# Splitting TensorE's first filler products over the arrival of the keys, and adding three between units

## The chip, the cores and the metric
One Trainium2 chip, all 8 of its cores. Every core runs the same program on its own 256 of the 2048 tokens (2 sequences of 1024; 4 cores to a sequence). The metric is the device time in microseconds of the slowest core. Before the change it is 129.35 us, the median of 3 runs (129.09 to 129.54).

## The reference
One "sandwich" layer in float32, width 128:

```python
x = x + _layernorm(attention(_layernorm(x)))      # 16 heads of 64, one shared key/value head, a null key in front
x = x + _layernorm(moe(_layernorm(x)))            # 8 gated experts, top 2, and a shared SwiGLU
```

In the attention, `kv = x @ Wkv` serves as keys and values of all heads, a learned null row stands ahead of it, the mask is causal, and the softmax is over all keys. The tokens of a core are every fourth one of its sequence, so that all cores see the causal mask alike. Only the attention's start bears on this change: the layer norm of the 1024 keys' tokens, their turning, the products for keys and queries, and the row maxima of the first heads.

## The kernel before, in words
**Start.** SyncE issues all loads in one queue (lines 434 to 439). The tokens of the keys come first, in three parts: tiles 0 and 1, tiles 2 and 3, tiles 4 to 7 (`KEYS_AT_A_TIME`), each with a semaphore of its own (`keys_loaded[0..2]`). Then come the identity and small weights (`wide_sb`), the query weights, the masks. VectorE takes the statistics of each part as it comes (`statistics`, line 1267), then the scales, and with ScalarE normalizes the eight tiles (lines 1288 and 609). VectorE's order is: statistics of parts one, two and three, then the scales of the first half; so the first normalized tile waits for the third part.

**TensorE's order.** All of it is written out by hand. It begins with products whose result nobody reads: `keep_warm(WARM[0], ...)` at line 955 multiplies a constant bf16 tile of 128x128 by itself, repeated to 512 columns, 24 times, into a bank of `misc`. They wait only for two constants set by GpSimd. Then eight transposes turn the normalized tiles (line 960), the keys' products run (line 965, three per half, high and low parts of the split float32 numbers), the first quad's queries (line 779), three more such filler products (`WARM[1]`, line 979), and the 14 maximum units of the first quad of heads (`maximum_unit`, line 794).

**Units.** There are four quads of heads. For each a unit multiplies 128 query columns by up to 512 keys into a bank of `misc`, and VectorE takes the row maximum (lines 1188 and 1192). `misc` has three banks (`MB = 3`), so `take` makes a unit wait until VectorE has read the one three uses earlier. In the first quad the units run alone, with nothing but small steps between them: the query correction behind unit 2 (line 986), transposes of the values in front of unit 6 (lines 993 and 995, behind unit 5), the turning of the maxima behind unit 6 (line 802), and `score(0)` behind unit 9 (lines 837, 841 and 865), which is the first to write `scores[:, 0, :, :]` since the tokens' transposes were read from it. In the later quads units stand between score steps and products with the values, so TensorE is closely filled.

**After that** the four quads run through scores, exponentials and weighted values, then the projection, the two norms, the gating, and the experts' products. None of it is touched.

The first lines of the tensor block:

```python
            pe.wait_ge(eps_ready, 1)
            keep_warm(WARM[0], misc[:, MB - 1, :])

            pe.wait_ge(wide_loaded, 16)
            for t in range(KB):
                pe.wait_ge(norm_act if NORM_ENGINE[t] == "act" else norm_done, NORM_NO[t])
                mm = pe.transpose(scores[:, 0, t * P // CH, t * P % CH:t * P % CH + P], xn[:, t, :], ident)
```

Of the kernel before, what the change touches and what calls it, by code (L numbers as in the profile page):

```python
# [61 lines left out]
def sandwich_layer(nc, x_own, x_keys, wq, wide_f, wide_b, wout, w_up, sw2, w2, select, out):  # L62
# [24 lines left out]
    PIECES = pieces_of_hidden(E, HID, SHID)  # L87
    NPC = len(PIECES)
    SHARED = [i for i, (_, _, gate) in enumerate(PIECES) if gate is None]
    gated = {i: n for n, i in enumerate(i for i in range(NPC) if i not in SHARED)}  # L90
    GATES = select.shape[1]
# [26 lines left out]
    def total(parts):  # L118
        return sum(QH * (t1 - t0) for _, t0, t1 in parts)
# [32 lines left out]
    for g in range(KB):  # L152
        seen = P * (g + 1) + 2
        n = -(-seen // CH)
# [10 lines left out]
    MB = 3  # L165
    FIRST_FILL = {1: ["max"] * 3, 2: ["max"] * 5, 3: ["max"] * 5 + ["q"], 4: ["max"] * 1, 5: ["mt"]}

    WARM = (24, 3, 3, 8)
    FILL = {0: ["max"] * 4, 1: ["max"] * 4 + ["q"], 2: ["max"] * 5, 3: ["max", "den", "mt"], 4: []}

    def fill_of(q):
# [38 lines left out]
    with ExitStack() as ctx:  # L210
# [3 lines left out]
        def sem(name):  # L214
            return ctx.enter_context(nc.semaphore(name))
# [58 lines left out]
        keys_pieces = keys_both[:].rearrange("p i n -> p (i n)")[:, 0:2 * N].rearrange("p (i d) -> p i d", d=D)  # L274
        BEHIND = min(NPC - 1, early_pieces.shape[1] - NPC)
        assert BEHIND + keys_pieces.shape[1] >= NPC and all(rows == P for _, rows, _ in PIECES[:-1])

        def down_low_part(i0, i1):
# [11 lines left out]
        scores = ctx.enter_context(nc.psum_tensor("scores", [P, 2, 2, CH], F32))  # L290
        o_ps = ctx.enter_context(nc.psum_tensor("o_ps", [P, CH], F32))
        misc = ctx.enter_context(nc.psum_tensor("misc", [P, MB, CH], F32))

        own_loaded, keys_loaded = sem("own_loaded"), [sem(f"keys_loaded{n}") for n in range(len(KEYS_AT_A_TIME))]
# [52 lines left out]
        def query_bank(q):  # L347
            return misc[:, use_no["q", q, 0] % MB, :] if q else scores[:, 1, 0, :]

        def queries_of(part, q, odd):  # L350

            return part[:, q % QB, :].rearrange("p (g r a n) -> p r a g n", g=KB, r=2, n=GQ)[:, odd]
# [5 lines left out]
        def pairs_of(bank):  # L358

            return bank.rearrange("p (a g n) -> p a g n", a=QH // 2, g=KB)  # L360
# [395 lines left out]
        def _(pe):  # L756
# [27 lines left out]
            def maximum_unit(q, i):  # L784
                g, c0, n, _, _ = units[i]
                queries_now = q_split[:, q % QB, :] if q else q_hi[:, 0, :]
                if i == 0:

                    pe.wait_ge(q_low if q else q_high, 2 * (q + 1))
                if q == 0:  # L790

                    pe.wait_ge(kv_high, 2 if c0 + n <= CH else 3)
                bank = take(("max", q, i))
                mm = pe.matmul(bank[:, 0:n], queries_now[:, g * P:(g + 1) * P], k_hi[:, c0:c0 + n], start=True,  # L794
                               stop=True)
                mm.then_inc(unit_filled, 1)

            def turn_maxima(q, half=1):

                pe.wait_ge(m_ready, q + half + 1)  # L800
                bank = take(("mt", q, half))
                pe.matmul(bank[DH:DH + KB, 0:P], m_all[:], ident, start=True, stop=True).then_inc(mt_filled, 1)
# [143 lines left out]
            def keep_warm(n, bank):  # L946

                some = key_scale[:].bitcast(BF16)
                for _ in range(n):
                    pe.matmul(bank.rearrange("p (j n) -> p j n", j=CH // P), some,  # L950
                              some.unsqueeze(1).broadcast_to([P, CH // P, P]), start=True, stop=True,
                              skip_group_check=True)

            pe.wait_ge(eps_ready, 1)
            keep_warm(WARM[0], misc[:, MB - 1, :])

            pe.wait_ge(wide_loaded, 16)
            for t in range(KB):
# [5 lines left out]
            def keys_of(h, weights, tokens, first=False, last=False):  # L964
                return pe.matmul(KV_BANKS[h], weights[:], tokens[:, h * CH:(h + 1) * CH], start=first, stop=last)
# [12 lines left out]
            keys_of(1, wkv_hi, xk_lo, last=True).then_inc(kv_filled, 1)  # L978
            keep_warm(WARM[1], misc[:, MB - 1, :])
            for i in range(U):  # L980
                maximum_unit(0, i)
                if i == 2:

                    pe.wait_ge(minus_ready, 1)
                    for odd in range(2):
                        mm = pe.matmul(pairs_of(query_bank(0)),
                                       minus_ident[:, (1 - odd) * DH:(1 - odd) * DH + P],
                                       queries_of(q_hi, 0, odd), start=False, stop=True, skip_group_check=True)
                    mm.then_inc(q_left, 1)
                if i == HALF_UNITS:  # L990

                    pe.wait_ge(kv_copied, 3)
                    pe.transpose(V_BANKS[1], kf[:, P:N + 1:P], ident[0:DH, 0:DH])
                    for kb in range(KB):
                        mm = pe.transpose(V_BANKS[0][:, kb * DH:(kb + 1) * DH], kf[:, kb * P:(kb + 1) * P],
                                          ident[0:DH, 0:DH])
                    mm.then_inc(v_turned, 1)
                if i == TURN_AT - 1:
                    turn_maxima(0, 0)
                if i == FIRST_AT[0]:  # L1000
                    score(0)
                elif i == FIRST_AT[1]:
                    pe.wait_ge(v_copied, 2)
                    score(1)
# [59 lines left out]
            def turn_tokens(t):  # L1064
                pe.wait_ge(norm_done, len(tiles_of("dve")) + t + 1)
                pe.transpose(TURN_BANKS[t], xn[:, t, :], ident).then_inc(turned, 1)

            keep_warm(WARM[2], scores[:, 0, 1, :])
            turn_tokens(0)
            keep_warm(WARM[3], scores[:, 0, 1, :])  # L1070

# [430 lines left out]
```

## Time and profile before

| what | value |
|---|---|
| median of 3 runs, slowest core | 129.35 us (129.09 to 129.54) |
| the profiled execution's own time | 130.24 us |
| its span on the slowest core (core 2) | 128.4 us |
| spans of the eight cores | 124.8 to 128.4 us |
| granted TensorE clock, mean of a core | 0.976 to 1.000 |
| busy share on core 2: TensorE, VectorE, ScalarE, GpSimd | 91%, 71%, 60%, 62% |

The span runs from the first to the last instruction of a core in one profiled execution; its own time (130.24) also has what lies around the span. Times of rows are microseconds from the span's start of the core named. "PE" is a matmul, "PEld" the load of its weights, which overlaps others; the ends of matmuls are modelled, so consecutive ones overlap in the rows. In brackets stands the idle time ahead of an instruction and what ended it. "PEclk" is the granted share of TensorE's full clock of 2.4 GHz; it reads 1.00 at the very start as well, where nothing is recorded of it.

### The profile page before, as it was taken

The page shows a single profiled execution, that of the slowest core. Times are in us where ns is not written, and L with a number is a line of the kernel's source. Part 1 is how long each engine was busy: PE and PEld are TensorE (multiplying, and loading weights), DVE is VectorE, ACT ScalarE, POOL GpSimd, SP SyncE. Part 2 cuts the span into 40 slices and gives each one's busy share as a digit, 9 for nine tenths or more (in the row PEclk, how much of TensorE's full clock was granted, in tenths as well). Part 3 has the DMA queues.
Part 4 walks back from the last instruction along what each step waited for, and adds up shares of the span by engine and source line. Part 5 has one row for each costly group of instructions (what it writes and reads, how often), then busy time and mean ns, then how long its engine had stood idle before and what let it go on. Part 6 is the DMA issues. An engine that isn't in the chain of part 4 may idle for free.

```text
span 128.4 us, 2343 instructions; the slowest of 8 cores (124.8 to 128.4 us)
## 1 busy us (share of the span) xinstructions
PE 116.6 (91%) x788; PEld 83.7 (65%) x788; DVE 90.9 (71%) x251; ACT 77.4 (60%) x166; POOL 79.9 (62%) x82
## 2 busy tenths in 40 slices
PE   6966999999887999999999999999989999999970
PEld 2324846677563676546654566779479999988950
DVE  5539278877878476875656995766548588999923
ACT  4017497756366848215866335065759799965581
POOL 6003574098998489991889809239190599957800
PEclk9999599999999999999999999999999999999999
DMA  3889999827204160030000000000000000000001
GB/s 75 145 251 276 202 229 316 239 37 226 82 0 120 20 190 0 0 84 0 0 5 0 0 0 0 8 0 0 0 5 0 0 0 0 5 3 0 0 0 41
DMA packets 6703, 8.21 MB, mean 64 GB/s; under 512 B 412, under 2 KB 5596, under 8 KB 6692
## 3 DMA queue, kind: packets, MB, share of 16 engines
q1 hardware_dynamic: 6692, 8.07, 25.0%
q8 instruction: 6, 0.10, 0.3%
q14 instruction: 5, 0.04, 0.1%
HBM read 7.15 MB, written 0.13 MB: 57 GB/s over the span
## 4 chain that ended last, share of the span: by engine, by line
PE 58%; POOL 11%; DVE 10%; issue 7%; DMA 5%; ACT 4%; POOLq 1%; SPq 1%; DVEq 0%
POOL probs L545 11%; PE o_ps L893 11%; PE misc L794 8%; PE scores L841 7%; PE scores L837 6%; DMA xk_sb<-x_keys 5%; PE scores L1098 4%; PE misc L893 3%; PE misc L808 2%; DVE misc L1188 2%; PE misc L779 2%; DVE q_hi L1213 2%; PE misc L941 2%; PE scores L865 2%; PE scores L950 1%
## 5 line engine op out<-in xcount | busy, mean ns | idle before, releaser
L419 POOL TENSOR_TENSOR psums<-psums,probs 128x512 f32<-128x512 f32 (+6 forms) x27 | 29.9, 1106 | 11.1 <-ACT probs L669 5.0
L669 ACT ACTIVATE probs<-scores 128x512 f32<-128x512 f32 (+3 forms) x20 | 15.2, 767 | 13.2 <-PE scores L865 7.3
L545 POOL TENSOR_TENSOR probs<-probs,comb_wide 128x256 f32<-128x256 f32 x22 | 18.5, 872 | 6.6 <-ACT comb_wide L740 4.5
L1188 DVE CUSTOM_DVE_ANT_0 misc<-misc,wideb_sb 128x258 f32<-128x258 f32 (+2 forms) x32 | 14.6, 470 | 9.5 <-PE misc L794 9.4
L480 POOL TENSOR_TENSOR wu_lo<-wu_raw,wu_hi 128x752 fp32r<-128x752 f32 x8 | 14.3, 1787 | 3.4 <-ACT wu_hi L584 3.4
L837 PE MATMUL scores<-q_split,keys_both 128*128 128x512 f32 (+3 forms) x48 | 15.9, 363 | 0.0
L841 PE MATMUL scores<-q_hi,keys_both 128*128 128x512 f32 (+3 forms) x48 | 15.1, 354 | 0.7 <-DVE q_hi L1213 0.6
L1404 DVE TENSOR_TENSOR q_split<-probs,q_hi 128x256 fp32r<-128x256 f32 (+1 forms) x24 | 14.9, 642 | 1.2 <-ACT q_hi L728 1.2
L1192 DVE TENSOR_REDUCE m_part<-misc 128x1 f32<-128x384 f32 (+2 forms) x24 | 12.9, 552 | 0.8 <-PE misc L794 0.7
L794 PE MATMUL misc<-keys_both,q_split 128*128 128x258 f32 (+5 forms) x42 | 11.6, 361 | 0.6 <-DVE m_part L1188 0.6
L893 PE MATMUL o_ps<-probs,v_sb 128*64 128x256 f32 (+6 forms) x108 | 12.0, 352 | 0.0
L728 ACT ACTIVATE q_hi<-probs 128x256 fp32r<-128x256 f32 (+1 forms) x24 | 9.6, 417 | 3.0 <-POOL probs L545 3.0
L662 ACT ACTIVATE psums<-scores 128x512 f32<-128x512 f32 (+1 forms) x6 | 4.4, 740 | 11.1 <-PE scores L865 7.2
L841 PEld LDWEIGHTS scores<-q_hi,keys_both 128*128 128x128 f32 x48 | 8.9, 188 | 3.0 <-issue 1.6
L1098 PE MATMUL scores<-xo_hi,wu_hi 128*128 128x256 f32 (+1 forms) x46 | 9.6, 290 | 0.8 <-DVE probs L1398 0.4
L1398 DVE TENSOR_TENSOR probs<-xk_sb,scores 128x256 f32<-128x256 f32 (+1 forms) x23 | 9.2, 410 | 1.4 <-ACT xk_sb L717 1.4
L837 PEld LDWEIGHTS scores<-q_split,keys_both 128*128 128x128 f32 x48 | 8.6, 188 | 1.9 <-issue 0.8
L893 PEld LDWEIGHTS o_ps<-probs,v_sb 128*64 128x64 f32 x108 | 6.5, 136 | 4.7 <-issue 2.9
L794 PEld LDWEIGHTS misc<-keys_both,q_split 128*128 128x128 f32 x42 | 6.6, 189 | 4.3 <-issue 2.4
L950 PE MATMUL misc<-key_scale 128*128 128x512 bf16 x27 | 8.5, 482 | 1.0 <-POOL eps_sb L469 1.0
L717 ACT ACTIVATE xk_sb<-scores 128x256 f32<-128x256 f32 (+1 forms) x23 | 8.6, 381 | 1.1 <-DVE probs L1398 0.8
L1098 PE MATMUL scores<-xo_hi,wu_lo 128*128 128x256 f32 (+1 forms) x46 | 9.1, 279 | 0.0
(195 smaller groups left out, 263.6 us busy)
## 6 DMA issues: line engine op xcount, KB each, us to landing
wu_raw<-w_up SPq DMA_DIRECT2D x8, 376.0 KB, 6.2
q_hi<-q_split SPq DMA_DIRECT2D x3, 256.0 KB, 4.8
wout_sb<-wout SPq DMA_DIRECT2D x1, 512.0 KB, 9.9
heads_out<-select SPq DMA_DIRECT2D x1, 504.0 KB
psums<-wq SPq DMA_DIRECT2D x1, 384.0 KB, 7.1
xk_sb<-x_keys SPq DMA_DIRECT2D x2, 128.0 KB, 3.0
xk_sb<-x_keys SPq DMA_DIRECT2D x1, 256.0 KB, 6.8
wideb_sb<-wide_b SPq DMA_DIRECT2D x1, 168.5 KB, 6.5
```

The source lines that it names most:

```text
L419: eng.tensor_tensor(acc, acc, probs[:, step_no[s] % NPB, off:off + w], ALU.add).then_inc(summed, 1)
L480: pool.tensor_tensor(wu_lo[:, :, chunk(c)], wu_raw[:, c % NRAW, :, :], wu_hi[:, :, chunk(c)].bitcast(F32), ALU.subtract).then_inc(up_low, 1)
L545: pool.tensor_tensor(hidden[0:rows, i % NH, :], hidden[0:rows, i % NH, :], comb_wide[0:rows, gate, :], ALU.mult).then_inc(scaled, 1)
L669: done = act.activation(probs[:, step_no[s] % NPB, 0:total(parts) - first], step_cols(s)[:, first:total(parts)], ACT.Exp)
L794: mm = pe.matmul(bank[:, 0:n], queries_now[:, g * P:(g + 1) * P], k_hi[:, c0:c0 + n], start=True, stop=True)
L837: pe.matmul(dst, k_hi[:, kb * P:(kb + 1) * P], q_split[:, q % QB, cols], start=first, stop=False, skip_group_check=True)
L841: return pe.matmul(dst, k_lo[:, kb * P:(kb + 1) * P], q_hi[:, par, cols], start=False, stop=True, skip_group_check=True)
L893: mm = pe.matmul(bank[odd * DH:(odd + 1) * DH, dst], v_sb[:, kb, :], parity_of(src, odd), start=kb == 0 and (t0 == 0 or q == QUADS - 1), s ...
L1098: mm = pe.matmul(up_bank(i)[0:rows, m, :], weights[:, m, c0:c0 + rows], tokens[:], start=m == 0 and weights is wu_hi and tokens is xo_hi, ...
L1188: dve.tensor_tensor_reduce(out=bank, in0=bank, in1=maskn[:, 3 * P + 2 - n:], scale=1.0, scalar=LOWEST, op0=ALU.add, op1=ALU.max, accum_out ...
L1192: dve.tensor_reduce(part, bank, AX_X, ALU.max).then_inc(unit_max, 1)
L1404: dve.tensor_tensor(hidden_lo[0:rows, i % NHS, :], hidden[0:rows, i % NH, :], hidden_hi[0:rows, i % NHS, :].bitcast(F32), ALU.subtract).th ...
```

## The change
The block of 24 first products becomes 16, followed by 0 behind the first part of the keys, 4 behind the second and 8 behind the third (28 in all). TensorE waits on the three loads' semaphores for it. In the first quad one more such product stands behind each of the units 4, 7 and 8, into `scores[:, 0, 1, :]`. `keep_warm` itself is unchanged.

```diff
-    WARM = (24, 3, 3, 8)
+    WARM = (16, 3, 3, 8)
+    WARM_LOADED, WARM_UNITS = (0, 4, 8), (4, 7, 8)
...
             keep_warm(WARM[0], misc[:, MB - 1, :])
+            for loaded, n in zip(keys_loaded, WARM_LOADED):
+                pe.wait_ge(loaded, 16)
+                keep_warm(n, misc[:, MB - 1, :])
...
                     mm.then_inc(q_left, 1)
+                if i in WARM_UNITS:
+                    keep_warm(1, scores[:, 0, 1, :])
                 if i == HALF_UNITS:
```

## Rows read from the trace of the kernel before

**Rows 1.** The page of core 2: the chain that ended last, by engine.
```profile
...
PE 58%; POOL 11%; DVE 10%; issue 7%; DMA 5%; ACT 4%; POOLq 1%; SPq 1%; DVEq 0%
```

**Rows 2.** The list of cores: span and mean granted TensorE clock.
```profile
...
core 2: 128.4 us, clock 0.987
...
core 4: 124.8 us, clock 0.998
core 5: 127.0 us, clock 0.987
core 6: 128.0 us, clock 0.976
core 7: 124.9 us, clock 0.992
```

**Rows 3.** Timeline of core 2, 0 to 17 us: start, duration, engine, what.
```profile
...
0.97 7.65 PE L950 MATMUL misc<-key_scale 128*128 128x512 bf16 x24 [0.97 <-POOL eps_sb L469]
...
4.87 0.49 DVE L1267 BATCH_NORM_STATS2 stats<-xk_sb 128x6 f32<-128x128 f32 x2 [0.63 <-DMA xk_sb<-x_keys]
...
5.22 0.15 PEld L950 LDWEIGHTS misc<-key_scale 128*128 128x128 bf16 x1 [0.28 <-issue]
...
5.64 2.48 PEld L950 LDWEIGHTS misc<-key_scale 128*128 128x128 bf16 x12 [0.28 <-issue]
...
8.58 0.87 DVE L1267 BATCH_NORM_STATS2 stats<-xk_sb 128x6 f32<-128x128 f32 x4 [2.81 <-DMA xk_sb<-x_keys]
...
10.40 0.75 PE L960 MATMUL scores<-wide_sb,xn 128*128 128x128 f32 x4 [1.77 <-DVE xn L1288]
...
12.47 0.76 PE L965 MATMUL scores<-early,wkv_hi 128*128 128x512 f32 x1
...
16.92 0.68 PE L794 MATMUL misc<-keys_both,q_hi 128*128 128x130 f32 x3
```

**Rows 4.** Slices of core 2: busy time of each engine, granted clock (PEclk), DMA.
```profile
6.00:8.00 2.00, 2.00 (x11) 0.88 (x9) 0.00 (x0) 0.10 (x1) 0.00 (x0) 1.00 0.68 146
...
12.00:14.00 2.00, 2.00 (x7) 1.45 (x8) 1.47 (x3) 1.84 (x5) 0.81 (x2) 0.62 1.01 239
14.00:16.00 2.00, 2.00 (x10) 1.81 (x8) 0.00 (x0) 0.60 (x1) 1.74 (x1) 0.53 1.01 199
```

**Rows 5.** Core 6: one slice and, below it, its TensorE timeline.
```profile
20.00:22.00 2.00, 2.00 (x8) 1.63 (x7) 1.16 (x3) 0.00 (x0) 0.00 (x0) 0.50 1.08 307
...
9.63 0.75 PE L960 MATMUL scores<-wide_sb,xn 128*128 128x128 f32 x4 [0.98 <-DVE xn L1288]
...
11.70 0.47 PE L965 MATMUL scores<-early,wkv_hi 128*128 128x512 f32 x1
```

**Rows 6.** Core 4: TensorE timeline.
```profile
...
8.00 0.60 PE L960 MATMUL scores<-wide_sb,xn 128*128 128x128 f32 x4
...
10.19 0.47 PE L965 MATMUL scores<-early,wkv_hi 128*128 128x512 f32 x1
```

**Rows 7.** Core 7: TensorE timeline.
```profile
...
9.02 1.20 PE L960 MATMUL scores<-wide_sb,xn 128*128 128x128 f32 x8
10.39 0.47 PE L965 MATMUL scores<-early,wkv_hi 128*128 128x512 f32 x1 [0.18 <-ACT early L570]
...
13.41 0.67 PE L794 MATMUL misc<-keys_both,q_hi 128*128 128x130 f32 x3
```

**Rows 8.** Timeline of core 2, weight loads of units in the first quad.
```profile
...
18.25 0.19 PEld L794 LDWEIGHTS misc<-keys_both,q_hi 128*128 128x128 f32 x1 [0.20 <-issue]
...
18.77 0.19 PEld L794 LDWEIGHTS misc<-keys_both,q_hi 128*128 128x128 f32 x1 [0.33 <-issue]
...
20.43 0.19 PEld L794 LDWEIGHTS misc<-keys_both,q_hi 128*128 128x128 f32 x1 [0.22 <-issue]
...
20.83 0.19 PEld L794 LDWEIGHTS misc<-keys_both,q_hi 128*128 128x128 f32 x1 [0.22 <-issue]
...
21.55 0.19 PEld L794 LDWEIGHTS misc<-keys_both,q_hi 128*128 128x128 f32 x1 [0.53 <-issue]
```

## The prediction

> **What bounds the kernel now.** The chain that ended last comes first: TensorE holds 58% of it, the next engine 11% [rows 1]. The list of cores comes second, as the time is that of the slowest of eight: cores 4 and 7 end near 124.8 us, cores 2, 5 and 6 at 128.4, 127.0 and 128.0, and these three have the lowest mean granted TensorE clocks (0.987, 0.987, 0.976) [rows 2]. Every core does the same amount of work, yet the five are spread over 3.6 us. Two things make the spread, both in the first 23 us.
>
> The first is when the keys come. On core 2 VectorE starts on the third part of the keys at 8.58 us, having waited 2.81 for the transfer, and the transposes of the normalized keys start at 10.40 [rows 3]; on cores 4 and 7 they start at 8.00 and 9.02 [rows 6, 7]. The first key product (line 965) starts at 12.47 on core 2, at 11.70 on core 6, at 10.19 and 10.39 on cores 4 and 7 [rows 3, 5, 6, 7].
>
> The second is TensorE's clock. On core 2 the 24 first products are in flight from 0.97 to 8.62 us; then TensorE stands still for 1.77 us until the transposes [rows 3]. After that the granted clock drops: 0.62 in the slice from 12 to 14 us, 0.53 from 14 to 16, where 6 to 8 us had 1.00 [rows 4]. At the lower level (1.2 GHz) a product of 512 columns takes 0.42 us (5.22 to 5.64), at the upper (2.4 GHz) 12 of them have their weights loaded within 2.48 us, 0.216 each [rows 3]. Core 6 has a shorter stop, 0.98 us, and loses its clock later: 0.50 in the slice from 20 to 22 us, behind the sparse maximum units of the first quad [rows 5].
>
> What a fall costs is read by aligning cores at the first key product. From there to the first unit (line 794) core 2 takes 16.92 - 12.47 = 4.45 us, core 7 takes 13.41 - 10.39 = 3.02 [rows 3, 7]: 1.43 us lost. They are not made up: from the first key product to the end core 2 needs 128.4 - 12.47 = 115.9 us, core 4 124.8 - 10.19 = 114.6 and core 7 114.5 [rows 2, 3, 6, 7]. Core 6 needs 128.0 - 11.70 = 116.3, so its later fall costs 1.7 [rows 2, 5].
>
> **The first products.** Before: 24 in one block. After: 16, then none behind the first part of the keys, 4 behind the second, 8 behind the third; four more in all. On core 2 the clock comes up at 5.64 with 11 products done, so the 16 end at 5.64 + 5 x 0.216 = 6.7 us and the 4 at 7.6; the second part was there at 4.87 [rows 3]. The last 8 wait for the third part: 8.58 + 8 x 0.216 = 10.3 us. The transposes' input is ready at 10.40 as before, since no DMA is issued elsewhere and neither VectorE nor ScalarE waits for a product of this block. So on the latest core the eight are hidden with 0.1 us to spare, and the standstill of 1.77 us becomes one of about 1.0 before the third part and 0.1 behind the products. Behind the waiting engine stand only the transposes, which need the same keys, so the added waits hold up nothing else. With products up to 0.1 us ahead of the transposes I expect no fall at 12 us: worth 1.43 us on core 2.
>
> On cores whose keys are early the four extra products do cost. Core 7 starts transposing at 9.02; with 28 products, if the 24 are what holds it, it starts at 9.02 + 4 x 0.216 = 9.9, its first key product slides from 10.39 to 11.3, and it ends at 124.9 + 0.9 = 125.8 us [rows 2, 7]. Core 4 starts at 8.00 and has its first key product 2.19 us later, where core 7 needs 1.37 [rows 6, 7]: a start at 8.9 gives 10.2 to 10.3, some 0.1 us lost. A clock that rises later than core 7's makes it worse: each microsecond of later rise puts the last product 1 - 0.216/0.42 = 0.5 us later. Even 1.5 us of it would end an early core at 126.6. These cores set the end only if the late ones come below that.
>
> **The three products between units.** They stand behind units 4, 7 and 8. On core 2 the weights of unit 4 and the next are loaded at 18.25 and 18.77, those of unit 7 and its next at 20.43 and 20.83, and of unit 8 and its next at 20.83 and 21.55 [rows 8]. A unit of 258 to 386 columns streams for 0.11 to 0.16 us at 0.216 us per 512 columns; that leaves 0.41, 0.24 and 0.56 us, each over the 0.216 of a product, and by the code each next unit waits for VectorE to release a bank of misc anyway. I take 0 for all three; with that cover gone they cost 3 x 0.216 = 0.65 us. They write the bank that score(0) overwrites later, both on TensorE, so nothing waits for them. All three land in the stretch ahead of core 6's fall: worth 1.7 us on a core in that state, nothing on the others.
>
> **The sum**, on the profiled execution (130.24 us, span 128.4, so 1.8 around it). Without falls the cores end at: core 2 12.47 + 114.6 = 127.1; core 6 11.70 + 114.6 = 126.3; core 7 125.8; core 4 lower. The slowest goes from 128.4 to 127.1, 1.3 us; by the direct price it is 1.43. I take 1.35: 130.24 - 1.35 = 128.9 us. The median of the runs shown, 129.35, is 0.9 us under the profiled execution; which cores fell there is not shown. I subtract the same 1.35 and get **128.0 us**. Bounds: nothing gained if the falls go on (129.35); 1.35 + 0.8 if the latest core's keys are as early as core 6's (127.2).
>
> **Rivals.**
> *Falls remain.* After the change a late core still stands still for 1 us before the third part, and keys later than 8.58 us lengthen that. Against it: core 6 stood still for 0.98 us and had its clock until well behind the transposes [rows 5]. If some core still falls in most runs, the time is 129.3 us. Chance 0.12. The Trainium skill, page "TensorE: Matmul & The Clock Gate", Part 4 (PE-mode transpose), says that the full clock does not engage for transposes, which it says do not count as busy in the same way. By that core 2 would still fall, since from 10.40 to 12.47 it does nothing but transposes, and the sum would be 129.3 us; core 6, with the same transposes from 9.63 to 11.70, speaks against it.
>
> *The falls did not set the unprofiled time.* The medians could come from late keys alone, and the profiled run would be an unlucky one. Against it: three of the five cores listed have a clock under 0.99 in the one profiled run. Time then 129.35. Chance 0.07.
>
> *Slower: the clock falls while TensorE waits for the third part.* Place: the new standstill from 7.6 to 8.6 us on core 2. Price: the last 8 products then run at 0.42, 8 x 0.2 = 1.6 us more, they end at 12.0, and the transposes start 1.6 us later than now. If the clock is only back behind the key products, the 1.43 of now is paid as well, and the time is 129.35 + 1.6 = 131.0 us. It decides where the fall comes ahead of the last products, that is before some 9 us; against it stand the 2 us of products at the upper level ahead of the wait. Chance 0.06. That the unit products and the extra first ones show while no fall is saved (129.35 + 0.65 = 130.0) has 0.02.
>
> *All cores dense.* In this trace eight cores run the first products together, and core 2's slice from 6 to 8 us is granted 1.00 [rows 4]. If four more per core tipped some shared limit, each core would lose at least one stretch such as core 2's, and the time would be 129.35 + 1.43 = 130.8 us. Chance 0.01. The Trainium skill, same page, Part 1 (The HAM clock gate), has such a rule: a die's clock is held lower once three of its cores run dense matmuls. The trace does not show it here.
>
> **How the numbers follow.** The forecast has 0.72. Its own bounds are 127.3 to 128.9; the range goes to 129.4 to take in the two cases of no change, and leaves out the slow ones and a tail below. About 0.3% (0.4 us) is what a measurement of this kernel can tell from no change. Faster by more: the forecast and a part of the first rival, 0.77; same: 0.14; slower: 0.09.
>
> **What would show it.** In the profile after: no slice with a clock under 1.00 between 8 and 24 us on any core; on the core with the latest keys eight products right behind their arrival, and transposes 1.8 us behind it; the first unit 3.0 us behind the first key product on every core, and 114.4 to 114.9 us from that product to the end; early cores up to 0.9 us longer than now; the loads of the units at unchanged distances. A clock under 1 on a core there, or a slowest core whose transposes start right behind its last product, would make the prediction wrong.

## The result and the profile after

The changed kernel takes 129.49 us (median of 21 runs), the kernel before 129.60 in 21 runs beside it. Three of the changed kernel's 21 runs are left out of every comparison and count below (two of about 140 us, in which the four cores of one die had a clock of 0.82 to 0.90, and one of 130.35 us); the median of the other 18 is 129.27. The ratio of the runs compared is 0.9952 with a 95% interval of 0.9928 to 0.9975: faster, by 0.48% or 0.6 us. The forecast was 128.0 us and 1.35 us of gain. The sign is right, the size is less than half, and 129.49 lies just above the stated range of 127.3 to 129.4.

The page of the changed kernel, slowest core (core 5): span, the clock in 40 slices of 3.2 us, the chain by engine.

```profile
span 127.8 us, 2358 instructions; the slowest of 8 cores (124.4 to 127.8 us)
...
PEclk9999999999996899999999999999999999999999
...
PE 61%; POOL 11%; DVE 9%; issue 7%; DMA 5%; ACT 4%; POOLq 1%; SPq 1%; DVEq 0%
```

The chain's shares answer to [rows 1]: TensorE has 61% where it had 58%. The line to read is the one of the clock: there is no digit under 9 in the first 12 slices, where all falls of the kernel before were (a fall is a stretch of a few us at the lower level), but there are a 6 and an 8 in the 13th and 14th, that is from 38 to 45 us. The list of cores answers to [rows 2].

```profile
core 0: 126.3 us, clock 0.995
core 1: 124.4 us, clock 0.996
core 2: 125.8 us, clock 1.000
core 3: 126.7 us, clock 0.997
core 4: 125.5 us, clock 1.000
core 5: 127.8 us, clock 0.987
core 6: 124.6 us, clock 0.997
core 7: 127.5 us, clock 0.987
```

Two cores still have a mean clock of 0.987, and they are the slowest two (127.8 and 127.5 us). The fall has not gone from them. It happens elsewhere, as the slices of core 5 show (engines' busy times as in [rows 4], then the granted clock, the DMA share and GB/s).

```profile
36.00:38.00 2.00, 1.02 (x6) 0.40 (x4) 1.44 (x5) 1.98 (x4) 1.75 (x3) 1.00 0.58 159
38.00:40.00 2.00, 1.75 (x10) 1.03 (x11) 1.94 (x3) 0.97 (x2) 1.84 (x4) 0.82 0.10 33
40.00:42.00 2.00, 2.00 (x14) 1.65 (x11) 0.42 (x1) 1.00 (x2) 1.05 (x1) 0.50 0.00 0
42.00:44.00 2.00, 2.00 (x12) 1.25 (x11) 0.74 (x4) 1.00 (x2) 0.00 (x0) 0.82 0.69 171
```

The clock goes to the lower level in the slice that starts at 38 us and is back before 44. Ahead of it TensorE is busy for only 1.02 of 2 us. Its timeline there:

```profile
35.15 0.87 PE L894 MATMUL o_ps<-probs,v_sb 128*64 128x256 f32 x8
37.01 0.39 PE L803 MATMUL misc<-wide_sb,m_all 128*8 128x128 f32 x2 [0.98 <-DVE m_all L1205]
37.32 0.73 PE L838 MATMUL scores<-q_split,keys_both 128*128 128x512 f32 x2
38.26 1.01 PE L842 MATMUL scores<-q_hi,keys_both 128*128 128x512 f32 x2 [0.21 <-DVE q_hi L1219]
...
39.27 1.12 PE L894 MATMUL o_ps<-probs,v_sb 128*64 128x192 f32 x8
```

This is the turn from quad 0 to quad 1. TensorE waits 0.98 us for the maxima of all units (line 803, in the kernel before line 802) and 0.21 us for the rows made of them. The kernel before has the same two stops, here on its core 7, whose clock did not fall:

```profile
...
35.62 0.38 PE L802 MATMUL misc<-wide_sb,m_all 128*8 128x128 f32 x2 [0.98 <-DVE m_all L1199]
...
36.88 1.01 PE L841 MATMUL scores<-q_hi,keys_both 128*128 128x512 f32 x2 [0.21 <-DVE q_hi L1213]
```

So the stop was in the trace that the prediction was made from, 0.98 us long on each of its eight cores. What that one execution did not show was a fall behind it.

### The profile page after: what moved, and what is told of

It is laid out like the page before. It is cut to its first block, busy times and chain, and to the rows that moved or that the text cites. A ratio compares the mean times of both kernels' runs of the same rounds, so it can differ in the third digit from the quotient of the medians.

```text
span 127.8 us, 2358 instructions; the slowest of 8 cores (124.4 to 127.8 us)
## 1 busy us (share of the span) xinstructions
PE 117.9 (92%) x795; PEld 84.1 (66%) x795; DVE 90.9 (71%) x251; ACT 77.6 (61%) x166; POOL 79.9 (62%) x82
## 4 chain that ended last, share of the span: by engine, by line
PE 61%; POOL 11%; DVE 9%; issue 7%; DMA 5%; ACT 4%; POOLq 1%; SPq 1%; DVEq 0%
POOL probs L546 11%; PE o_ps L894 11%; PE misc L795 9%; PE scores L842 8%; PE scores L838 7%; DMA xk_sb<-x_keys 5%; PE scores L1104 4%; PE misc L894 3%; PE misc L809 2%; PE misc L780 2%; PE scores L951 2%; PE misc L942 2%; DVE q_hi L1219 2%; PE scores L866 2%; DVE misc L1194 1%
## 5 line engine op out<-in xcount | busy, mean ns | idle before, releaser
L838 PE MATMUL scores<-q_split,keys_both 128*128 128x512 f32 (+3 forms) x48 | 16.5, 375 | 0.0
L842 PE MATMUL scores<-q_hi,keys_both 128*128 128x512 f32 (+3 forms) x48 | 15.7, 365 | 0.7 <-DVE q_hi L1219 0.6
L894 PE MATMUL o_ps<-probs,v_sb 128*64 128x256 f32 (+6 forms) x108 | 12.5, 362 | 0.0
L951 PE MATMUL misc<-key_scale 128*128 128x512 bf16 x31 | 9.3, 459 | 1.2 <-POOL eps_sb L470 1.0
## 6 DMA issues: line engine op xcount, KB each, us to landing
xk_sb<-x_keys SPq DMA_DIRECT2D x2, 128.0 KB, 3.0
```

The lines of the kernel that those rows point to most:

```text
L838: pe.matmul(dst, k_hi[:, kb * P:(kb + 1) * P], q_split[:, q % QB, cols], start=first, stop=False, skip_group_check=True)
L842: return pe.matmul(dst, k_lo[:, kb * P:(kb + 1) * P], q_hi[:, par, cols], start=False, stop=True, skip_group_check=True)
L894: mm = pe.matmul(bank[odd * DH:(odd + 1) * DH, dst], v_sb[:, kb, :], parity_of(src, odd), start=kb == 0 and (t0 == 0 or q == QUADS - 1), s ...
```

## The experiments

The variants ran in three groups, each on one chip with the same runs of the kernel before; ratios are compared within a group only, as the kernel before had a median of 130.8 us beside the first group, 129.73 beside the second and 129.66 beside the third. The medians are those of all runs. Besides the time one number is counted: of the cores of the runs compared, how many had a mean granted clock of 0.9875 or less. In all 13 profiles each such core shows at least one fall before the end, and no other core does. Where the falls of the other runs lay is not recorded. "Places": K the standstill for the keys, U the units, T the turn; those named are filled.

| variant | places filled | median us | ratio, interval | cores with a fall |
|---|---|---|---|---|
| changed kernel | K U | 129.49 | 0.9952 (0.9928 to 0.9975) | 20 of 144 |
| e3_turn | K U T | 128.91 | 0.9870 (0.9827 to 0.9913) | 0 of 48 |
| e1_first_only | K | 130.00 | 0.9952 (0.9917 to 0.9986) | 26 of 80 |
| e2_units_only | U | 130.04 | 0.9978 (0.9941 to 1.0016) | 32 of 88 |
| e4_block28 | K in part, U | 130.01 | 0.9930 (0.9890 to 0.9969) | 11 of 64 |
| kernel before, group 1 | none | 130.80 | | 108 of 184 |
| after_again (changed kernel) | K U | 129.44 | 0.9943 (0.9903 to 0.9982) | 7 of 80 |
| e5_turn_no_units | K T | 130.14 | 1.0013 (0.9977 to 1.0049) | 30 of 96 |
| e6_turn_two | K U T | 128.56 | 0.9905 (0.9872 to 0.9938) | 0 of 72 |
| e7_tied_24 | K U T | 128.80 | 0.9918 (0.9882 to 0.9955) | 0 of 48 |
| kernel before, group 2 | none | 129.73 | | 74 of 152 |
| e8_turn_only | T | 130.02 | 1.0027 (0.9992 to 1.0062) | 40 of 80 |
| e9_tied_24_turn_two | K U T | 128.48 | 0.9920 (0.9889 to 0.9952) | 0 of 48 |
| e3_again | K U T | 128.59 | 0.9925 (0.9899 to 0.9952) | 0 of 64 |
| kernel before, group 3 | none | 129.66 | | 65 of 136 |

**e3_turn: the turn filled as well.** The changed kernel, and at the first turn

```diff
+    WARM_TURN = 4
...
-                pe.wait_ge(m_ready, q + half + 1)
                 bank = take(("mt", q, half))
+                if q == 1:
+                    keep_warm(WARM_TURN, bank)
+                pe.wait_ge(m_ready, q + half + 1)
```

> The changed kernel plus 4 of the same products at the turn from quad 0 to quad 1, ahead of the wait for the maxima (line 803's transpose), where TensorE stands still for 0.98 us. Theory 1 (the change removed the falls at the keys and at the units, and what kept the gain small is a third place, this turn): no core shows a clock of 0.987 or less but for a rare one, no slice under 1.00 from 36 to 44 us, the slowest core spans 126.3 to 126.9 us, time 128.4 us, ratio to before 0.990 to 0.992. Theory 2 (the clock falls somewhere in most runs whatever is filled): falls go on in two thirds of the runs, at other places, ratio 0.995 as for the changed kernel. Cost if the four products are not hidden: up to 0.9 us more on every core, early cores' span from the first key product to the end 115.4 instead of 114.6.

No core of 48 had a fall, and the ratio is 0.9870. The timeline of its core 5 shows the four products where the 0.98 us stood, and the transpose right behind them:

```profile
36.58 1.04 PE L954 MATMUL misc<-key_scale 128*128 128x512 bf16 x4
37.63 0.39 PE L806 MATMUL misc<-wide_sb,m_all 128*8 128x128 f32 x2
```

and its slices keep the clock:

```profile
36.00:38.00 2.00, 1.99 (x15) 0.75 (x11) 1.46 (x5) 1.98 (x4) 1.75 (x3) 1.00 0.33 64
38.00:40.00 2.00, 1.75 (x8) 0.81 (x9) 1.91 (x3) 0.97 (x1) 1.84 (x4) 1.00 0.35 129
40.00:42.00 2.00, 2.00 (x21) 1.78 (x22) 1.02 (x2) 1.51 (x2) 1.63 (x1) 1.00 0.00 0
```

The gain is larger than the ratio expected (0.990 to 0.992), the time longer than the 128.4 us expected: the kernel before took longer in this group too (130.80 us). Core 1 had a mean of 0.989 with no fall before the end: its clock is 0.63 from 124 to 126 us and 0.50 behind, where TensorE has nothing to do, and that alone gives such a mean. The slowest core spans 127.4 us rather than the 126.9 expected. Its first key product starts at 12.6 us, though its last keys were there at 7.6: the transposes waited for another load, the identity they multiply with (`wide_sb`), and then for the normalizing.

```profile
core 1: 127.4 us, clock 0.989
...
core 5: 127.0 us, clock 0.991
...
10.00 0.44 PE L967 MATMUL scores<-wide_sb,xn 128*128 128x128 f32 x2 [0.46 <-DMA wide_sb<-wide_f]
```

The products cost nothing that can be seen. From the first key product to the end core 5 takes 127.0 - 12.2 = 114.8 us, as cores without a fall did before (114.5 to 114.8). Theory 1 stands in its count of falls, theory 2 falls: it expected falls at other places, and there were none.

**e1_first_only: only the first products are split** (`WARM_UNITS = ()`).

> Only the first products are split over the keys' arrival; no products between units. Theory 1: falls at 12 us gone, falls behind the units (start 5 to 8 us behind the first key product) on some core in part of the runs besides those at the turn; ratio 0.996 to 0.999. If the unit products did nothing: ratio 0.995 and the same share of cores at 0.987 as in the changed kernel (20 of 152).

26 of 80 cores fell, against 108 of 184 before and 20 of 144 with the units' products too. The ratio, 0.9952, is better than expected and the very one of the changed kernel, so the time does not show here that the unit products are worth anything; only the count does. Its profile (of a run of 132.19 us that is not among those compared) has two cores (3 and 4) that fall 4.7 and 4.9 us behind their first unit, and one at the turn, core 1, whose clock stays low for 6.8 us and whose span is 130.4; none falls near the keys. By the count the keys' part does something of its own; the unit products are settled by e5_turn_no_units below.

**e2_units_only: only the products between units** (24 first ones in one block).

> Only the three products between units; the 24 first ones in one block. Theory 1: the late cores still fall behind the keys' gap, at 11 to 13 us, in nearly every run, ratio 0.998 to 1.001; the span from the first key product to the end stays at 114.6 us on cores without a fall, as the three products are hidden. If they are not hidden it is 114.9 to 115.3.

As expected: three cores fall near the first key product, one at the turn, none behind the units; ratio 0.9978, not to be told from 1. Core 3 of it shows the old fall in full:

```profile
10.00:12.00 2.00, 1.20 (x6) 0.64 (x6) 1.52 (x8) 1.87 (x7) 0.45 (x1) 1.00 1.02 304
12.00:14.00 2.00, 2.00 (x8) 1.26 (x8) 1.56 (x3) 1.93 (x5) 0.73 (x1) 0.78 1.05 273
14.00:16.00 2.00, 2.00 (x10) 1.81 (x8) 0.00 (x0) 0.60 (x1) 1.82 (x1) 0.50 1.03 219
```

Its cores without a fall take 114.6 to 114.7 us from the first key product to the end: the unit products are hidden.

**e4_block28: the changed kernel with 28 first products in one block**, without the waits on the keys.

> The changed kernel with all 28 first products in one block and no wait for the keys. Theory 1 with the number of products as what matters: the late cores' standstill shrinks from 1.8 to 0.9 us and their clock mostly holds; early cores as in the changed kernel (0.9 us later than before); ratio 0.995. Rival, the tie to the arrival matters: with keys at 7.8 us or later the clock still falls at 11 to 13 us, share of cores at 0.987 over 0.2 a run and core, ratio 0.997 to 1.000.

The share of cores with a fall is 0.17 (11 of 64), so most late cores hold their clock with four more products alone. But a fall at the keys comes back: on core 1, whose third part of the keys came at 7.9 us,

```profile
12.00:14.00 2.00, 2.00 (x7) 1.43 (x6) 1.39 (x2) 1.67 (x5) 0.85 (x2) 0.51 1.05 260
14.00:16.00 2.00, 2.00 (x10) 1.65 (x10) 0.12 (x1) 0.72 (x2) 1.69 (x1) 0.64 0.98 187
```

This core stood still for only 0.47 us ahead of its transposes, and it waited for the identity, not for the keys. Core 5 of the same profile stood still for 1.59 us, its last keys having come later (8.5 us), and kept its clock:

```profile
9.73 0.44 PE L961 MATMUL scores<-wide_sb,xn 128*128 128x128 f32 x2 [0.47 <-DMA wide_sb<-wide_f]
...
10.29 0.75 PE L961 MATMUL scores<-wide_sb,xn 128*128 128x128 f32 x4 [1.59 <-DVE xn L1291]
```

So the length of the stop does not tell which core falls. None of the profiles of a kernel with tied products, that is with products that wait for the arrival of the keys, has a fall at the keys (K filled: 9 profiles, 72 cores). The time cannot be told from the changed kernel's, with which it did not share a group. That tying to the arrival is needed rests on one fall and is not shown.

**after_again: the changed kernel beside variants.**

> The changed kernel itself, beside the variants on one chip. Theory 1 (three places of falls; the changed kernel has lost two): about one core in seven at a mean clock of 0.987, two runs of three with such a core, ratio 0.992 to 0.996, and where its profile shows a fall it is at the turn, 38 to 42 us. Rival (falls anywhere): falls at other places in the profile.

7 of 80 cores fell, 6 of 10 runs had at least one; the one fall of its profile (core 5) is at the turn again, from 39.4 us. Over both series the runs without any fall took 128.15 to 128.53 us (9 of them), those with one 128.63 to 129.93: it is the falls that move the time of the changed kernel.

**e5_turn_no_units: keys and turn filled, units open** (`WARM_UNITS = ()`, `WARM_TURN = 4`).

> Split first products and 4 products at the turn, but none between the units of the first quad. Theory 1: only the units' place is open, so some cores fall 5 to 8 us behind their first key product; share of cores at 0.987 some 0.1 to 0.2 (with only the first part of the change it was 26 of 80 with both places open), ratio 0.991 to 0.994, clearly above the 0.987 of the variant with all three. If the unit products are worth nothing: no core at 0.987 and ratio 0.987.

This is a miss in size: 30 of 96 cores fell where a tenth to a fifth was expected, and nothing is left of the gain (1.0013). All 12 runs had at least one core with a fall. Its profile has three (cores 5, 6, 7), all 4.4 to 4.8 us behind the first unit. The slices of core 6, engines' busy times and then the granted clock:

```profile
18.00:20.00 2.00, 1.70 (x10) 0.83 (x8) 1.72 (x5) 1.96 (x5) 1.01 (x1) 1.00 1.08 303
20.00:22.00 2.00, 2.00 (x6) 1.72 (x7) 1.58 (x4) 0.16 (x2) 0.21 (x1) 0.52 1.08 316
22.00:24.00 2.00, 2.00 (x12) 1.61 (x11) 0.65 (x3) 1.18 (x3) 0.00 (x0) 0.63 1.00 273
```

Beside e6_turn_two, which has the unit products (and two products less at the turn), this shows what they are worth: 30 of 96 cores against none of 72, on one chip. Alone open, the units' place is hit more often than the turn, and three hidden products of 0.2 us close it. The keys' place was never the only one open, so its own share is not measured.

**e6_turn_two: all three places, with 2 products at the turn.**

> All three places filled, but 2 products at the turn instead of 4, so that TensorE still stands still for some 0.5 us there. Theory 1, with how long the engine stands still deciding: few falls left at the turn, share of cores at 0.987 under 0.05, ratio 0.987 to 0.990. If only the full cover helps: share near the changed kernel's 0.14, ratio 0.992 to 0.995.

No fall in 72 cores, though TensorE still stands still for 0.44 us there; the ratio, 0.9905, is a little above the 0.987 to 0.990 expected:

```profile
36.09 0.61 PE L954 MATMUL misc<-key_scale 128*128 128x512 bf16 x2
37.13 0.39 PE L806 MATMUL misc<-wide_sb,m_all 128*8 128x128 f32 x2 [0.44 <-DVE m_all L1208]
```

**e7_tied_24: all places, first products 16 + 0 + 0 + 8** (`WARM_LOADED = (0, 0, 8)`).

> As the variant with 4 products at the turn, but none behind the second part of the keys: 16 + 0 + 0 + 8 = 24 first products, as many as before the change. If early cores' four extra products cost what I said, cores with keys before 6.5 us are up to 0.9 us shorter, the earliest core spans 124.4 to 124.8 us, and the slowest core is unchanged, as it has late keys. Late cores then stand still for some 1.9 us ahead of the last eight: if that brings falls back (theory 1 says it may on the latest ones), share of cores at 0.987 is 0.02 to 0.1 and ratio 0.988 to 0.992; if not, 0.987.

No fall, although late cores now stand still for longer ahead of the last eight. On an early core the eight follow the arrival and the transposes start at 7.9 us, as before the change, where in the changed kernel the earliest starts at 8.5 (core 1; core 6 at 8.7):

```profile
0.98 4.92 PE L954 MATMUL misc<-key_scale 128*128 128x512 bf16 x16 [0.98 <-POOL eps_sb L471]
6.15 1.89 PE L954 MATMUL misc<-key_scale 128*128 128x512 bf16 x8 [0.26 <-DMA xk_sb<-x_keys]
7.88 0.73 PE L967 MATMUL scores<-wide_sb,xn 128*128 128x128 f32 x4
```

The median core of the runs compared spans 125.5 us, in e6_turn_two 126.0. The ratio, 0.9918, cannot be told from that of e6_turn_two, and is not the 0.987 expected without falls: what early cores gain is not seen in the time of the slowest.

**e8_turn_only: the kernel before with 4 products at the turn.**

> The kernel before with 4 products at the turn and nothing else. Theory 1 (three places, and the slowest of eight cores pays as long as any of them is open): the falls at the keys and at the units go on, every run has a core at 0.987, share of cores 0.35 to 0.5, ratio 0.997 to 1.000, though the turn was the only place left in the changed kernel. If the turn were the place that matters most: ratio under 0.994.

40 of 80 cores fell, every run had one, and the ratio is 1.0027 with 1 in its interval, somewhat above the value expected. Filling the place that was the changed kernel's last is worth nothing by itself.

**e9_tied_24_turn_two: the fewest products that had no fall.**

> 16 + 0 + 0 + 8 first products, three between units, 2 at the turn: the fewest products of the variants that had no fall. Theory 1: no core at 0.987, ratio to before the same as the variant with 28 first and 4 turn products within 0.2%, since the slowest core is one with late keys, where all are hidden; the median core 0.3 to 0.5 us shorter. If early cores' extra products set the end: 0.3% or more faster than that variant.

128.48 us, 0.9920, no fall. **e3_again** on the same chip:

> The variant with 28 first products, three between units and 4 at the turn once more, on the chip of these two: no core at 0.987, ratio 0.987 to 0.992.

128.59 us, 0.9925, no fall in 64 cores. The times are the same, as expected; that the median core would be 0.3 to 0.5 us shorter with fewer products was a miss (125.85 and 125.9 us). The ratio of e3_again is just above the 0.987 to 0.992 expected, where the same kernel had 0.9870 in the first group: so much does a ratio move from chip to chip. Both beat the kernel before by 0.8% (1.1 us). That a kernel with all three places filled beats the changed kernel is not firm by the time: within the second group it is 0.9905 and 0.9918 beside 0.9943, with intervals that overlap. The count of falls shows it: none in 120 cores against 7 in 80 within that group, none in 280 against 27 in 224 over all.

## Why the prediction was wrong in size and right in sign

**What bounds the kernel.** That cores differ by keys and clock held, with one more cause. In every profile the slowest core was one with a fall or, without falls, one with late keys, but for e3_turn, where the identity was late. The price of a fall held nearly. For the turn it is read in the changed kernel: core 5 needs 127.8 - 11.65 = 116.1 us from the first key product to the end, core 6 124.6 - 10.09 = 114.5, so 1.6 us, between the 1.43 and 1.7 of [rows 2 to 7]. The 1.43 itself is a little high: it compares a late core with an early one. Core 6 of the kernel before, which is late and had not yet fallen, takes 14.85 - 11.70 = 3.15 us to its first unit, so the fall of core 2 cost 4.45 - 3.15 = 1.3.

**The first products** did what was said. On core 5 (third part of the keys at 7.77 us):

```profile
0.97 6.54 PE L951 MATMUL misc<-key_scale 128*128 128x512 bf16 x20 [0.97 <-POOL eps_sb L470]
7.79 1.90 PE L951 MATMUL misc<-key_scale 128*128 128x512 bf16 x8 [0.28 <-DMA xk_sb<-x_keys]
9.58 0.75 PE L964 MATMUL scores<-wide_sb,xn 128*128 128x128 f32 x4
...
11.65 0.47 PE L969 MATMUL scores<-early,wkv_hi 128*128 128x512 f32 x1
```

The eight products start behind the arrival, TensorE does not stand still ahead of the transposes, and these come 1.8 us behind the keys, as in [rows 3]. The clock held here, and between 8 and 24 us on all eight cores, as the prediction had named for its sign. No core's keys came later than 7.8 us in this profile, so the standstill of 1.0 us ahead of the last eight did not arise in it; it did in others (0.93 us on core 1 of e1_first_only), without a fall.

**The rule on transposes.** Core 0 of the changed kernel did nothing but transposes from 9.28 to 11.43 us, with 0.41 us of standstill, and had no fall (mean clock 0.995). The same timeline shows the three unit products (line 951, below):

```profile
9.28 0.90 PE L964 MATMUL scores<-wide_sb,xn 128*128 128x128 f32 x4
10.59 0.84 PE L964 MATMUL scores<-wide_sb,xn 128*128 128x128 f32 x4 [0.41 <-DVE xn L1294]
11.43 0.47 PE L969 MATMUL scores<-early,wkv_hi 128*128 128x512 f32 x1
...
16.14 0.39 PE L951 MATMUL scores<-key_scale 128*128 128x512 bf16 x1
...
18.37 0.39 PE L951 MATMUL scores<-key_scale 128*128 128x512 bf16 x1
...
18.78 0.39 PE L951 MATMUL scores<-key_scale 128*128 128x512 bf16 x1
```

The Trainium skill's "TensorE: Matmul & The Clock Gate", Part 4 (PE-mode transpose), says that transposes do not engage the full clock; by that rule the cores would have fallen here, and the measurement decides against it.

**Early cores** pay on some cores only, and don't set the end. Core 4 (keys at 5.93 us) starts its transposes behind the 28th product, and its key product 0.5 to 0.75 us later than those in [rows 6, 7]. Core 1 has its keys as early (5.91 us), but its 28 products took 7.68 us instead of 8.74, and its first key product starts at 9.87 us, earlier than any in [rows 3 to 7]: on core 1 the clock rose behind 7 products, on core 4 behind 12. Core 4, then core 1:

```profile
0.98 8.74 PE L951 MATMUL misc<-key_scale 128*128 128x512 bf16 x28 [0.98 <-POOL eps_sb L470]
9.55 1.04 PE L964 MATMUL scores<-wide_sb,xn 128*128 128x128 f32 x8
10.93 0.47 PE L969 MATMUL scores<-early,wkv_hi 128*128 128x512 f32 x1 [0.34 <-ACT early L571]
...
13.95 0.68 PE L795 MATMUL misc<-keys_both,q_hi 128*128 128x130 f32 x3
...
0.98 7.68 PE L951 MATMUL misc<-key_scale 128*128 128x512 bf16 x28 [0.98 <-POOL eps_sb L470]
```

From the first key product of core 4 to the first unit it is 13.95 - 10.93 = 3.02 us, the number forecast (late cores need 3.15); and it spans 125.5 us, 2.3 less than the slowest.

**The products between units** cost 0, as taken. From the first unit to the tenth it is 19.24 - 14.58 = 4.66 us with them (core 0), and 18.70 - 14.03 = 4.67 on core 0 of the kernel before.

**The step that failed** is the sum: "Without falls the cores end at ...", taken as the state after the change. It went through two places and let the falls be gone with them. The rival "Falls remain" named the keys' standstill as what could keep them, with a chance of 0.12 and a time of 129.3; what came is nearly that time by another place, the turn, which no step looked at. About one core in seven still falls (20 of 144), and the three falls in the changed kernel's two profiles are all at the turn. With eight cores and the slowest one counting, that is 1 - (1 - 0.14)^8 = 0.7 of the runs if cores fall independently (an estimate; 13 of 18 measured). The typical run before and the typical run after both have a fall, so the gain of 1.35 us does not come. With the third place filled the gain became 0.8% to 1.3%, around the 1.0% forecast; so what was wrong is how many places had to be closed, not what closing is worth.

**The base** was the smaller error. The median of before rose from 129.35 in 3 runs to 129.60 in 21. Runs of the changed kernel with no fall took 128.4, 0.4 above the forecast; 129.60 - 1.35 would have been 128.25.

**The other rivals.** No profile shows a fall while TensorE waited for the third part of the keys. That falls did not set the unprofiled time is refuted for the typical run: every one of the 59 compared runs of the kernel before had a core with one, and the changed kernel's runs without any are all faster than those with one. Late loads alone can still cost as much now and then: one run of e6_turn_two took 129.55 us without a fall. No limit shared by cores showed: no core of the 18 compared runs has a mean clock under 0.968, what a fall of double length gives (core 1 of e1_first_only, 0.967).

## What to carry to other kernels

When the time is the slowest of several cores and each may meet with a loss that comes and goes, closing one cause gains little until all are closed: with one place open nearly every run still has a core that pays. One profile shows where losses happened, not where they can; so list every stretch in which the engine is sparse, on all cores, and compare it with those that were hit. Filler products in front of a wait that is longer than they are cost nothing; here 2 for a stop of 0.98 us were enough. Collect the mean clock of every core in every run, and count: the falls told the kernels apart where their times did not.

## What the runs showed of the hardware

The falls of TensorE's clock come and go from core to core and run to run in one and the same kernel: 247 of 472 cores in the compared runs of the kernel before. What decides which core falls stays open. They keep to few places: in 13 profiles all of them start either within 1.2 us of the first key product, 4.4 to 5.1 us behind the first unit, or 24.1 to 24.7 us behind it. In each place TensorE had been idle in part just before, by 0.16 to 1.95 us at a time. From the first key product to the end the cores without a fall take 114.4 to 114.9 us in all 13 profiles, those with a single fall behind that product 115.9 to 116.4. Against the usual 114.7 a fall costs 1.2 to 1.4 us at the keys and 1.4 to 1.7 at the other two places. How often a place or a core is hit is not told by its longest stop. At the keys a core with 0.47 us fell while one with 1.59 did not. The units have stops of 0.16 and 0.3 us only and were hit on 31% of the cores when alone open, the turn with its 0.98 us on 9 to 14%. The arrival of the last keys differs between the cores of one run by up to 2.8 us (VectorE starts on them at 5.8 us on core 4 and at 8.6 on core 2 of the kernel before), with the same loads issued at the same time on both (at 0.73 and 0.74 us).
